# Encoder-decoder attention: value bias as a product, values and last normalisation on ScalarE, maximum rows copied from ScalarE's queue, transposes one head later

## The edit

The value bias is no longer broadcast to all partitions and added by VectorE. It is split into three bf16 rows during the self-attention before it, and TensorE adds it by one product of those rows with ones, ahead of the value products into the same bank. ScalarE takes the values from PSUM, multiplies them by the mask and writes them straight into their padded place (two operations, one for each half of the positions, at head 5); VectorE's addition and GpSimd's four products go. The last normalisation moves from VectorE (head 10) to ScalarE (head 9), as a scale and a shift; GpSimd computes the negated mean and the shift for it. The maximum rows are copied by DMA from ScalarE's queue, right after ScalarE's own copy out of PSUM, and no longer from SyncE's. The first transposes move from head 11 to head 12. ScalarE runs one step more at the end.

```diff
--- before.py
+++ after.py
@@ -59,7 +59,7 @@
 PREPARED = 28
 QUADS = 4
 PROJECT = (0,0,3,3)
-TURN0, TURN1 = 11, 2
+TURN0, TURN1 = 12, 2
 
 
 E0, G0, HID0 = 16, 4, 176
@@ -341,6 +341,8 @@
                 for u in range(-3, NPAIR):
                     if u == 0:
                         cross.store_rows(sp)
+                    if u == 5:
+                        cross.spread_bias(sp)
                     step(u, stages_of(u))
                 for u in range(-3, NB):
                     cross_step(u)
@@ -525,7 +527,7 @@
                 cross_step = cross_scalar(act)
                 for u in range(-3, NPAIR):
                     step(u, stages_of(u))
-                for u in range(-1, NB + 1):
+                for u in range(-1, NB + 2):
                     cross_step(u)
 
             @block.vector
@@ -693,6 +695,8 @@
                 cross_step = cross_gpsimd(pool)
                 for u in range(-3, NPAIR):
                     step(u, stages_of(u))
+                    if u == 3:
+                        cross.split_bias(pool)
                 cross_step(-3)
                 cross_step(-2)
                 step(NPAIR, stages_of(NPAIR))
@@ -714,11 +718,15 @@
         self.w_q, self.w_k, self.w_v = sb("w_q", [P, P]), sb("w_k", [P, P]), sb("w_v", [P, P])
         self.biases = sb("biases", [P, 2])
         self.b_q = sb("b_q", [P, 1])
-        self.b_v = sb("b_v", [P, P])
         self.upper = sb("upper", [P, 2])
         self.mask_row = sb("mask_row", [P, NB, T1])
         self.mask_col = sb("mask_col", [P, NB, KC])
-        self.v_pad = sb("v_pad", [P, 3, KC, H1, 32])
+        self.v_pad = sb("v_pad", [P, 3, KC, QUADS * (P + DH1)])
+        self.bias_row = sb("bias_row", [1, P])
+        self.bias_left = sb("bias_left", [1, KC, P])
+        self.bias_rows = sb("bias_rows", [1, PARTS, KC, P], BF16)
+        self.bias_parts = sb("bias_parts", [PARTS, KC * P], BF16)
+        self.bias_ones = sb("bias_ones", [PARTS, P], BF16)
         self.mask_b = sb("mask_b", [NB, T1])
         self.kinds = sb("mask_src", [NB, PARTS, T1])
         self.left = sb("mask_left", [NB, PARTS, T1])
@@ -736,7 +744,7 @@
     def fetch(self, sp):
         loads = ((self.w_q[:], self.inputs["l0x_q"]), (self.w_k[:], self.inputs["l0x_k"]), (self.w_v[:], self.inputs["l0x_v"]),
                  (self.mask_row[:], self.inputs["mask"].unsqueeze(0).broadcast_to([P, NB, T1])),
-                 (self.b_v[:], self.inputs["l0x_bv"].broadcast_to([P, P])), (self.mask_col[:], self.inputs["mask_col"]),
+                 (self.bias_row[:], self.inputs["l0x_bv"]), (self.mask_col[:], self.inputs["mask_col"]),
                  (self.upper[:], self.inputs["upper"]))
         for dst, src in loads:
             sp.dma_start(dst, src).then_inc(self.loaded, 16)
@@ -749,8 +757,29 @@
             sp.dma_start(self.scratch[:, :, e], self.rows[:].rearrange("b (x m) s t -> b x m (s t)", x=2)) \
                 .then_inc(self.rows_stored, 16)
 
+    def values(self, slot, kc):
+        return self.v_pad[:, slot, kc].rearrange("p (k w) -> p k w", k=QUADS)[:, :, 0:P].rearrange("p k (q x) -> p k q x", q=4)[:, :, :, 0:DH1]
+
+    def split_bias(self, pool):
+        pool.wait_ge(self.loaded, self.loads)
+        self.bass.gpsimd.memset(self.bias_ones[:], 1.0).then_inc(self.prepared, 1)
+        row = self.bias_row[:].unsqueeze(1).broadcast_to([1, KC, P])
+        rows = [self.bias_rows[:, n] for n in range(PARTS)]
+        self.bass.gpsimd.tensor_scalar(rows[0], row, 1.0, 0.0, ALU.mult, ALU.add).then_inc(self.prepared, 1)
+        pool.wait_ge(self.prepared, PREPARED + 2)
+        self.bass.gpsimd.tensor_tensor(self.bias_left[:], row, rows[0], ALU.subtract).then_inc(self.prepared, 1)
+        pool.wait_ge(self.prepared, PREPARED + 3)
+        self.bass.gpsimd.tensor_scalar(rows[1], self.bias_left[:], 1.0, 0.0, ALU.mult, ALU.add).then_inc(self.prepared, 1)
+        pool.wait_ge(self.prepared, PREPARED + 4)
+        self.bass.gpsimd.tensor_tensor(rows[2], self.bias_left[:], rows[1], ALU.subtract).then_inc(self.prepared, 1)
+
+    def spread_bias(self, sp):
+        sp.wait_ge(self.prepared, PREPARED + 5)
+        for n in range(PARTS):
+            sp.dma_start(self.bias_parts[n:n + 1], self.bias_rows[:, n].rearrange("o c t -> o (c t)")).then_inc(self.loaded, 16)
+
     def clear(self, pool):
-        pads = self.v_pad[:].rearrange("p s c (k q) w -> p (s c) k q w", k=QUADS)
+        pads = self.v_pad[:, :, :, 0:H1 * 32].rearrange("p s c (k q w) -> p (s c) k q w", k=QUADS, w=32)
         self.bass.gpsimd.memset(self.v_pad[:], 0.0).then_inc(self.cleared, 1)
         pool.wait_ge(self.cleared, 1)
         for n in range(QUADS):
@@ -799,7 +828,7 @@
     def semaphore(name):
         return ctx.enter_context(nc.semaphore("a1_" + name))
 
-    w_q, w_k, w_v, b_q, b_v, biases = cross.w_q, cross.w_k, cross.w_v, cross.b_q, cross.b_v, cross.biases
+    w_q, w_k, w_v, b_q, biases = cross.w_q, cross.w_k, cross.w_v, cross.b_q, cross.biases
     upper, mask_row, mask_col, v_pad, scratch = cross.upper, cross.mask_row, cross.mask_col, cross.v_pad, cross.scratch
     source = before.xt[:].rearrange("p s c t -> p (s c t)")[:, 0:3 * T1].rearrange("p (s t) -> p s t", s=3)
     qk = before.xt[:, 2]
@@ -809,7 +838,6 @@
     stack = (stacks[:, 2, 0], stacks[:, 2, 1], stacks[:, 0, 0])
     probs_at = HALF1 * 2 * T1
     probs = before.stack[:].rearrange("p s t -> p (s t)")[:, probs_at:probs_at + 16 * BANK].bitcast(F32).rearrange("p (n t) -> p n t", n=8)
-    v_tmp = sb("v_tmp", [P, KC, P])
     neg_max = sb("neg_max", [P, 2, 2, 2, 4])
     rest = sb("rest", [P, 2, 2, 2, 4])
     max_parts = sb("max_parts", [P, 2, 2, 2, PARTS, 4], BF16)
@@ -821,6 +849,7 @@
     stats = sb("stats", [P, 6])
     mean_var = sb("mean_var", [P, 2])
     var_eps = sb("var_eps", [P, 1])
+    neg_mean, shift = sb("neg_mean", [P, 1]), sb("shift", [P, 1])
     rstd = sb("rstd", [P, 1])
     src_loaded = [Signal(ctx.enter_context(nc.semaphore(f"a1_src_loaded{s}")), 0, 16) for s in range(3)]
     STACKS = (SLOTS + 2) * 16
@@ -831,8 +860,7 @@
     qk_copied = signal("qk_copied", 2)
     split = signal("split", 5)
     v_done = signal("v_done", 1)
-    v_added = signal("v_added", 1)
-    padded = signal("padded", 4)
+    padded = signal("padded", KC)
     max_scores = signal("max_scores", H1)
     max_taken = signal("max_taken", H1)
     max_split = signal("max_split", 8)
@@ -850,8 +878,8 @@
     added = signal("added", 1)
     stated = signal("stated", 1)
     moments = signal("moments", 1)
-    eps_added = signal("eps_added", 1)
-    rooted = signal("rooted", 1)
+    eps_added = signal("eps_added", 2)
+    rooted = signal("rooted", 2)
     done = signal("done", 1)
 
     B, C, PV, QKB = (0, 1), (2, 3), (6, 7, 5), 4
@@ -866,12 +894,6 @@
             need(sp, v_done, u - 3, 1)
             sp.dma_start(source[:, u % 3], ins["ctx"][u]) \
                 .then_inc(src_loaded[u % 3].sem, 16)
-
-        def stack_max(u, j):
-            need(sp, max_copied, u, j + 1)
-            for e in range(2):
-                dst = stack[u % 3][MAX1 + 64 * e:MAX1 + 64 * e + 2 * GAP1 + 1:GAP1, 4 * j:4 * j + 4, 0]
-                sp.dma_start(dst, max_rows[12 * e:12 * e + 12, j]).then_inc(max_in[j].sem, 16)
 
         def stack_masks(a):
             for x in range(2):
@@ -898,13 +920,9 @@
                 need(sp, scores, u - 1, H1)
                 stack_masks(a)
                 stack_parts(a, 0)
-            if "C" in stages:
-                stack_max(u, 1)
             if "A" in stages:
                 for n in range(1, SLOTS):
                     stack_parts(a, n)
-            if "B" in stages:
-                stack_max(u + 1, 0)
 
         return step
 
@@ -934,8 +952,12 @@
                     if a in (1, 2):
                         need(pe, before.added, NPAIR - 1, a)
                     need(pe, summed, u - 2, 2)
+                    if a == 0:
+                        pe.wait_ge(cross.loaded, cross.loads + PARTS * 16)
+                    pe.matmul(psum[:, turn_bank, 0:KC * P], cross.bias_ones[:], cross.bias_parts[:], start=True, stop=False,
+                              skip_group_check=True)
                 mm = pe.matmul(psum[:, turn_bank, kc * P:(kc + 1) * P], source[:, a % 3, kc * P:(kc + 1) * P],
-                               w_v[:], start=True, stop=True)
+                               w_v[:], start=False, stop=True, skip_group_check=True)
                 if kc == KC - 1:
                     mm.then_inc(v_done.sem, 1)
 
@@ -944,11 +966,11 @@
                 if kc == 0:
                     need(pe, exps, w, 4 * k + 4)
                     if k == 0:
-                        need(pe, padded, w, 4)
+                        need(pe, padded, w, KC)
                         need(pe, max_copied, w, 2)
                 for qd in range(4):
                     mm = pe.matmul(psum[32 * qd:32 * qd + 32, PV[w % 3], k // 2 * T1:(k // 2 + 1) * T1],
-                                   v_pad[:, w % 3, kc, 4 * k + qd],
```

(48 more changed lines are left out.)

## The program it belongs to

```python
def _L0_xattn_ref(target, source, target_mask, source_mask, Wq, bq, Wk, bk, Wv, bv):
    q = jnp.einsum('oc,bct->bot', Wq, target) + bq[None, :, None]
    k = jnp.einsum('oc,bcs->bos', Wk, source) + bk[None, :, None]
    v = jnp.einsum('oc,bcs->bos', Wv, source) + bv[None, :, None]
    ...
    dot = jnp.einsum('bhdt,bhds->bhts', q, k) / math.sqrt(HEAD_DIM)
    mask = target_mask[:, :, :, None] * source_mask[:, :, None, :]
    dot = mask * dot - (1.0 - mask) * NEG
    amap = jax.nn.softmax(dot, axis=-1) * mask
    out = jnp.einsum('bhts,bhds->bhdt', amap, v)
    return out.reshape(b, HEADS * HEAD_DIM, t)

x = _layernorm(x + _L0_attn_ref(x, ...), axis=-1)
x = _layernorm(x + _L0_xattn_ref(x, ctx_2048, mask, mask, ...), axis=-1)
x = _layernorm(x + _L0_ffn_ref(x, ...), axis=-1)
...
```

## The kernel as it stood

| what | value |
|---|---|
| executions | 1085.24, 1091.12, 1091.21 us; median 1091.12 |
| profiled execution | 1094.09 us, span 1092.3 us |
| mean granted TensorE clock | 0.877 of full speed |
| busy, share of the span | PE 840.6 us (77%), DVE 644.7 (59%), ACT 431.0 (39%), POOL 407.5 (37%) |
| encoder-decoder steps, in the span | roughly 222 to 500 us |
| 310 to 340 us of it: busy of 30.00 us | PE 24.14, DVE 23.66, ACT 17.78, POOL 16.70; granted clock 0.89 |

### Its profile

The page is one execution under the profiler, slowest core; times in us unless marked ns, Lnnn a source line. Parts: engine busy times, 40 slices in busy tenths (PEclk is TensorE's granted clock), DMA queues, the critical chain, the costliest instruction groups (busy, mean ns, idle before and its releaser), DMA issues. The chain is left out here.

```text
span 1092.3 us, 19820 instructions
## 1 busy us (share of the span) xinstructions
PE 840.6 (77%) x6534; PEld 571.3 (52%) x6567; DVE 644.7 (59%) x1349; ACT 431.0 (39%) x991; POOL 407.5 (37%) x650
## 2 busy tenths in 40 slices
PE   3699888788787888885366999729778275999996
PEld 2466666433232333322143888627667263877875
DVE  6467775477887778783562111046777595455454
ACT  1133332227665656664212344316545152222221
POOL 5755461365665656533056000073543372000000
PEclk8799999869898979887778899959889656999998
DMA  3945532223222322212963334330101120000000
GB/s 101 211 102 105 162 72 53 55 69 84 71 75 69 81 65 71 56 27 67 378 210 124 98 115 126 95 118 20 39 20 20 53 84 0 1 20 20 0 19 19
DMA packets 86338, 86.72 MB, mean 79 GB/s; under 512 B 8329, under 2 KB 81505, under 8 KB 85553
## 3 DMA queue, kind: packets, MB, share of 16 engines
q1 hardware_dynamic: 82993, 76.77, 25.2%
q0 software_dynamic: 3264, 8.92, 2.8%
HBM read 40.51 MB, written 19.40 MB: 55 GB/s over the span
## 5 line engine op out<-in xcount | busy, mean ns | idle before, releaser
L1087 DVE TENSOR_REDUCE a_neg_max<-psum 128x2 f32<-128x512 f32 x256 | 167.1, 677 | 39.4 <-PE psum L976 38.4
L1039 ACT ACTIVATE stack<-psum 128x512 f32<-128x512 f32 x256 | 146.5, 596 | 76.1 <-PE psum L986 74.9
L976 PE MATMUL psum<-stack 64*128 64x256 bf16 x512 | 102.5, 303 | 19.8 <-DVE a_neg_max L1087 18.9
L2238 PE MATMUL psum<-m_ht_parts,m_w_parts 128*128 x432 | 108.1, 402 | 1.7 <-ACTq L112 1.7
L986 PE MATMUL psum<-stack 64*128 64x256 bf16 x512 | 100.9, 293 | 5.6 <-DMA stack<-a_max_rows 5.1
L950 PE MATMUL psum<-stack,a_v_pad 128*32 128x256 f32 x1024 | 90.3, 428 | 4.6 <-ACT stack L1039 1.8
L2238 PEld LDWEIGHTS psum<-m_ht_parts,m_w_parts 128*128 128x128 f32 x432 | 81.2, 193 | 17.6 <-issue 2.0
L976 PEld LDWEIGHTS psum<-stack 64*128 64x128 bf16 x512 | 33.8, 99 | 97.8 <-DVE a_neg_max L1087 71.8
L581 DVE TENSOR_REDUCE neg_max<-psum 128x4 f32<-128x512 f32 x64 | 43.7, 686 | 51.4 <-PE psum L447 51.4
L1621 DVE COPY m_r_t<-psum 128x512 f32<-128x512 f32 x24 | 15.6, 686 | 86.1 <-PE psum L1532 86.1
L2332 POOL TENSOR_SCALAR m_mean_sq<-m_mean_var 128x4 f32<-128x4 f32 x4 | 0.8, 198 | 174.5 <-DVE m_mean_var L2320 174.5
(11 more groups left out here) (293 smaller groups left out, 1939.3 us busy)
## 6 DMA issues: line engine op xcount, KB each, us to landing
stack<-parts SPq DMA_DIRECT2D x48, 256.0 KB, 5.1
stack<-parts SPq DMA_DIRECT2D x96, 128.0 KB, 2.6
expert_rows<-m_zeros SPq DMA_DIRECT2D x1, 6144.0 KB, 25.5
m_r_tok<-expert_rows SPq DMA_DIRECT2D x12, 512.0 KB, 4.3
expert_results<-m_y_tok SPq DMA_DIRECT2D x12, 512.0 KB, 3.2
stack<-mask_scratch SPq DMA_DIRECT2D x32, 128.0 KB, 2.7
m_w<-in_l0m_w SPq DMA_DIRECT2D x1, 4096.0 KB, 22.4
m_w<-in_l0m_w SPq DMA_DIRECT2D x1, 2816.0 KB, 12.0
```

What stands on the lines that cost most here:

```text
L976: mm = pe.matmul(psum[:, B[n % 2], qc * T1:(qc + 1) * T1], head[:, 0, qc * P:(qc + 1) * P], head[:, 1], start=True, stop=True)
L1039: nc.scalar.activation(probs[:, (n ^ 1) % 8], psum[:, C[n % 2]], ACT.Exp).then_inc(exps.sem, 1)
L1087: nc.vector.tensor_reduce(neg_max[:, j, :, n % 2, n % 8 // 2], psum[:, B[n % 2]].rearrange("p (c t) -> p c t", t=T1), AX.X, ALU.max, negat ...
L2238: mm = pe.matmul(psum[:, 2 * n + t % 2], w_parts[:, wp, n, kc, t * P:(t + 1) * P], ht_parts[:, hp, kc, tokens], start=(kc, wp, hp) == prod ...
```

## A guess before measuring

The prediction took the loop through GpSimd to bound the encoder-decoder steps. It charged 0.3 to 0.5 us a step, 5 to 8 in all, plus 1 us for the bias products and their preparation: 1098 us, range 1082 to 1117.

## On the chip

Slower: a run takes 5.4% more time than it did.

| | before | after |
|---|---|---|
| median of four executions | 1088.19 us (1085.24 to 1091.21) | 1148.98 us (1146.42 to 1150.84) |
| ratio | | 1.0536, 95% interval 1.0497 to 1.0574 |
| profiled execution, span | 1094.09, 1092.3 us | 1149.76, 1147.9 us |
| mean granted TensorE clock | 0.877 | 0.853 |
| first to last start of an encoder-decoder exponential | 237.5 to 500.2 us | 236.6 to 553.8 us |

The change makes the kernel slower by 5.4%. The span grew by 55.6 us, and the stretch between the first and the last exponential of the encoder-decoder steps by 54.5 us (262.7 to 317.2): the loss is in these steps, on average about 3.4 us in each of sixteen. The preparation of the bias rows in the self-attention shows no cost; the first exponential even starts 0.9 us earlier.

A forecast was written before the change was run, and what follows sets the result against it.

The forecast's parts named there:

- the later transposes take 0.95 us off the GpSimd loop: Encoder-decoder steps: transposes one head later were to shorten the loop through GpSimd by about 0.95 us, half of TensorE's 1.93.
- 0.77 us for each of ScalarE's copy issues: ScalarE in each encoder-decoder step: four copy issues of 0.77 us each, if they hold it as long as SyncE's queue.
- ScalarE's 4.8 us of idle time in a step against 4.3 us of new work: ScalarE per step: 4.8 us idle, against 1.2 us of arithmetic and four copy issues, 4.3 together; step loss 0.3 to 0.5.
- the maximum rows come over 1 us later: At a step's first scores: the rows, already last in with 0.42 us of wait, were to come over 1 us later.
- the normalisation on ScalarE wait for GpSimd's shift: Head 9: ScalarE's exponential stands behind a normalisation waiting for the shift, at about 313.2 us; GpSimd's added work 0.6 us.
- the wait move from the transposes to the scores: TensorE gets on with head 11 at about 314.3 us and head 12 at 314.5, the old place; gain nearly nil.
- the prediction put 0.47: The last normalisation, moved to ScalarE ahead of the ninth head's exponential, was to take 0.47 us there.

## Afterwards

### Why the prediction was wrong

**What happened.** The prediction was 1098 us with a range up to 1117; the kernel takes 1149. The main cause is two parts of the change together: the first transposes (of the maxima of eight heads) one head later, and the maximum rows that come of them copied from ScalarE's queue. With these two alone put into the kernel before, it took 1146.6 us, 1.0539 times its time, and the whole change makes 1.0536. Alone, the later transposes cost 1.7% (1109.3 us) and the queue 1.5% (1108.2 us); together they cost more than the sum.

**The loop that was not priced.** Each step has two loops. One runs through GpSimd, from the last maximum of a step by the splits to the first transposes and the last heads; it set the step before, 17.2 us from the transposes at 297.11 us to those at 314.31. The other runs from the transposes by ScalarE's copy, the DMA and the landing of the maximum rows to the first scores of the next step, and through its heads, with ScalarE's exponentials, back to the transposes. Before, it took 4.2 us to the first scores (301.32) and then 13.0 to the transposes, 1.93 of which TensorE only waited for GpSimd: 15.3 us of its own, so 1.9 to spare. With the first transposes at head 12 alone, one step took 4.23 + 13.53 = 17.76 us: one more head lay in the loop, and TensorE, which now stood 1.34 us for the rows, ran the projections behind them at 1.22 us for two in place of 0.70. That is 2.5 us more, and all but 0.6 of it went into the spare time. With the queue as well it took 4.7 + 15.8 = 20.5 us (transposes at 310.12, first scores at 314.77, transposes at 330.57), and now there was nothing left to hide 2.7 us more; within them, at 323.78, TensorE stood 1.68 us for an exponential that came behind ScalarE's second pair of issues.

Longer stretches agree. Ten steps took 173.8 us before (transposes at 279.96 to transposes at 453.74 us), of which TensorE waited 16.3 at the transposes for GpSimd; with the queue alone they took 178.4 us and with the later transposes alone 180.6, and in both that wait was gone. An estimate from these: without the wait, 157.5 us before, to which the one part adds 20.9 and the other 23.1, 201.5 us for both. The pair took 204.8. That the pair costs more than its parts is measured; that the spare time of the loop is the reason is read from these timelines and supported by this estimate.

**Step by step.**

- The prediction let the later transposes take 0.95 us off the GpSimd loop. The wait at the transposes did go (15.6 us in 169 before, none after). But the change took the step out of that loop, so this gave nothing; the head stood in the other loop, where it cost 1.7% alone. The prediction treated the wait of 1.93 us as something to remove. It was the spare time of the loop through the rows.
- The prediction took 0.77 us for each of ScalarE's copy issues, if they hold ScalarE as long. They do. Two took 1.49 us, and ScalarE's next operation came 1.56 to 1.62 us after the one before. The Trainium skill, in DMA: Bandwidth & Descriptors, section Issuing engines are not separate DMA queues, says that initiating DMAs on several engines saves only the sequencer's time for it, "which is usually small relative to the DMA itself". For these 6 KB copies the trace disagrees on the size: with 0.75 us for one issue, the rows were there 1.6 us after the end of the second.
- The prediction set ScalarE's 4.8 us of idle time in a step against 4.3 us of new work, and let a step lose 0.3 to 0.5 us: this is the term of its sum that failed. The step lost about 3.4 us (54.5 us over sixteen). Idle time was added up over a step, while the holds fall at two places: behind the copy at head 13, ahead of the next exponentials, and at head 3, where TensorE then waits 1.53 us for an exponential. (The 4.8 us also count only the idle time ahead of exponentials, 48.1 us in 169; in all ScalarE was idle for 61 of these. With all of it counted, the term would have come out smaller still.) With the copies alone put back on SyncE's queue, the changed kernel took 1116.7 us, 2.4% over the kernel before in place of 5.4%.
- The prediction had the maximum rows come over 1 us later. TensorE's wait for them grew from 0.42 us in a step of the kernel before to 2.18, and with the later transposes alone it was already 1.34. No more than the 0.3 to 0.5 us, for this and for ScalarE's work together, was charged for it. The late rows pushed the projections, ScalarE's copies of them and then GpSimd itself, which waited 1.71 us for them: the GpSimd loop, which was taken to set the step, was itself made longer.
- The prediction had the normalisation on ScalarE wait for GpSimd's shift, and the wait move from the transposes to the scores, at no gain. With the moved arithmetic alone this is what the trace shows (3.08 us of ScalarE's wait, 2.01 of TensorE's behind it, no wait at the transposes that follow), though it cost 1.3% where nothing was charged. In the changed kernel ScalarE waits for the shift in one step of the sixteen only: it comes so late that the shift is ready, and the arithmetic adds nothing to the pair.
- The normalisation took 0.60 us on ScalarE where the prediction put 0.47, which is what an operation with one column operand of this size takes there; the normalisation has two. The Trainium skill, in ScalarE: Activation LUTs, section What ACT_TABLE_LOAD costs, gives about 93 ns for each such operand. The trace agrees roughly, with 0.13 us.

**Left open.** How the longer loop divides among the head, the held queue and the lower clock was not measured apart, nor what each of the two pairs of issues in a step costs. With the queue alone, TensorE stood 1.67 us in one step for an exponential behind the pair after head 3 and 0.54 behind the other pair.

### What to carry to other kernels

A wait that an engine shows before one operation may be the spare time of another loop that passes through the same place: before shortening it, follow the data of that operation on to the next step and see how late they arrive there. Idle time of an engine in sum says little on what it can take over; look at what stands behind the new work in its order, and count a DMA issue as work of the engine that issues it (here 0.75 us). Two changes that are each partly hidden by the same spare time can cost more together than one by one, so a bundle is best tried in parts.

### What the runs showed of the hardware

Two DMA issues of 6 KB each hold ScalarE's queue for 1.49 us, as they held SyncE's for 1.54: nothing of ScalarE's own runs in that time, 1.56 to 1.62 us between its operations. And in the changed kernel a stand of TensorE of some 2.2 us ahead of the first scores went with the half clock in the products behind it: the query projection took 0.72 us a product on average there, and 0.49 before. With the later transposes alone, where the stand was 1.3 to 1.8 us, most steps show the same, but not all: behind a stand of 1.67 us the two products took 0.70 us.
